# Forward stage of a four-layer spectral kernel: the last three of 16 groups take both channels in one matmul

**Profiler page.** How to read it: one execution, slowest core, us unless ns; L and a number is a source line. 1 busy time by engine, 2 the same in 40 slices (tenths; PEclk the granted TensorE clock), 3 DMA queues, 4 the chain that set the end, 5 groups by cost and what they waited for, 6 DMA issues and landing times. The chain is left out here.

```text
span 850.9 us, 20987 instructions; the slowest of 8 cores (836.7 to 850.9 us)
## 1 busy us (share of the span) xinstructions
PE 635.6 (75%) x8935; PEld 418.0 (49%) x8935; DVE 531.8 (62%) x1078; ACT 280.6 (33%) x467; POOL 286.2 (34%) x318
## 2 busy tenths in 40 slices
PE   8787887988546666656776656647899988989767
PEld 5666766865314444234444323335245343447656
DVE  2988776678635576475655486427989697734214
ACT  3555544422201110111111011013758675833111
POOL 5999884599998000000000000006312224100000
PEclk9999999988967787688678778768899999989898
DMA  8999996469899999999999999446684435533453
GB/s 262 324 342 334 335 325 224 177 185 326 294 337 342 344 342 342 342 341 327 340 348 346 335 339 345 177 127 193 148 181 100 115 75 149 154 113 90 113 157 143
DMA packets 47000, 211.31 MB, mean 248 GB/s; under 512 B 16488, under 2 KB 27080, under 8 KB 33468
## 3 DMA queue, kind: packets, MB, share of 16 engines
q1 hardware_dynamic: 39462, 199.83, 72.0%
q0 software_dynamic: 2528, 6.25, 2.8%
q10 hardware_dynamic: 4918, 3.89, 1.5%
HBM read 183.22 MB, written 9.44 MB: 226 GB/s over the span
## 5 line engine op out<-in xcount | busy, mean ns | idle before, releaser
L752 DVE TENSOR_TENSOR B_cross<-B_pm,L_diag 128x1024 f32<-128x1024 f32 x63 | 77.2, 1225 | 125.7 <-PE B_pm L820 124.2
L820 PE MATMUL B_pm<-L_w,B_sz 128*32 128x256 f32 x960 | 85.5, 516 | 67.5 <-DMA L_w<-in_L_conv_w 67.5
L820 PE MATMUL B_pm<-L_w,L_shared 128*32 128x256 f32 x1024 | 85.1, 492 | 55.0 <-DMA L_w<-in_L_conv_w 52.6
L644 POOL DMA_DIRECT2D K_im<-B_y x2 | 1.4, 680 | 278.4 <-ACT B_y L719 278.4
L521 PE MATMUL A_ph<-A_fh,L_once 128*64 128x68 f32 x2048 | 74.4, 227 | 24.2 <-issue 21.3
L820 PEld LDWEIGHTS B_pm<-L_w,B_sz 128*32 128x32 f32 x960 | 37.2, 139 | 106.3 <-issue 53.9
L521 PEld LDWEIGHTS A_ph<-A_fh,L_once 128*64 128x64 f32 x2048 | 72.2, 140 | 32.3 <-issue 23.8
L820 PEld LDWEIGHTS B_pm<-L_w,L_shared 128*32 128x32 f32 x1024 | 39.0, 135 | 93.0 <-issue 44.2
L757 DVE TENSOR_REDUCE B_r<-B_cross 128x128 f32<-128x1024 f32 x63 | 76.9, 1220 | 2.2
L413 POOL COPY L_once<-L_w 128x768 f32<-128x768 f32 (+2 forms) x60 | 71.2, 1236 | 10.5 <-PE A_ph L521 5.5
L1421 ACT ACTIVATE C_square<-C_wk,K_shut 128x2048 f32<-128x2048 f32 x32 | 63.1, 1993 | 7.4 <-DVE C_wk L1570 7.4
(11 more groups left out here) (207 smaller groups left out, 1095.4 us busy)
## 6 DMA issues: line engine op xcount, KB each, us to landing
L_w<-in_L_conv_w SPq DMA_DIRECT2D x56, 2048.0 KB, 27.3
L_w<-in_x SPq DMA_DIRECT2D x20, 1024.0 KB, 16.5
L_once<-in_x SPq DMA_DIRECT2D x12, 1024.0 KB, 13.9
L_w<-in_L_conv_w SPq DMA_DIRECT2D x20, 512.0 KB, 14.4
C_copies<-C_xt SPq DMA_DIRECT2D x40, 128.0 KB, 4.1
L_once<-in_L_conv_w SPq DMA_DIRECT2D x8, 512.0 KB, 8.6
C_four<-in_x_own SPq DMA_DIRECT2D x4, 1024.0 KB, 9.6
C_copies<-in_L_conv_W SPq DMA_DIRECT2D x2, 2048.0 KB, 9.2
```

The source lines that it names most:

```text
L752: dve.tensor_tensor(cross[:], P_m[half][:, :].rearrange("p (n b) -> p n b", b=8), l0.diag[:].unsqueeze(1).broadcast_to([128, 128, 8]), ALU ...
L820: ins = pe.matmul(P_m[half][kg * 32:kg * 32 + 32, at:at + 256], SZ[kw % 2][:, 2 * half + k2, hh * 4 + kg, 2 * s:2 * s + 2] .rearrange("p r ...
```

**Starting point.**

| | us |
|---|---|
| time, median of 3 runs (lowest to highest) | 855.56 (848.92 to 856.99) |
| profiled execution: its own time | 852.73 |
| profiled execution: span of the slowest core (all cores 836.7 to 850.9) | 850.9 |
| TensorE matmul busy | 635.6 (75%) |
| TensorE weight load busy | 418.0 (49%) |
| VectorE busy | 531.8 (62%) |
| ScalarE busy | 280.6 (33%) |
| GpSimd busy | 286.2 (34%) |
| DMA, mean over the span | 248 GB/s |

**Reference program.**

```python
# x: 64 x 64 x 64 positions (d, h, w), 32 channels, f32
x = x + spectral3d(_gn(x), w1..w4)     # layer 0: the change lies in its forward half
x = x + spline(_gn(x), grid, W)        # layer 1
x = x + binary_conv3x3(_gn(x), W, b)   # layer 2
x = x + spectral2d(_gn(x), W)          # layer 3

def _gn(v, G=16, eps=1e-5):            # per image and group of 2 channels
    m, s = mean(g), var(g)
    return (g - m) / sqrt(s + eps)

def spectral3d(x, ...):
    X = rfftn(x, s=(127, 127, 127))    # only 32 x 32 x 16 modes are kept
    ...                                # 32 x 32 channel mixing per mode, inverse transform
```

**Change tried.** Groups 13, 14 and 15 are transformed with one matmul each, whose stationary operand is both channels' 2 x 64 columns, in place of two matmuls of 64 columns. They lie in the third bank (groups 11 to 15). The waits of VectorE and TensorE for the statistics' tables (`s_stat_in`) go from ahead of the loop, and from step 1, to the first `deviations` and the first `means`, in step 9. (VectorE's first use of a table, `mine`, is there.)

```diff
+        WHOLE = range(13, 16)
...
             def deviations(q):
                 dve.wait_ge(st.s_pmean, q + 1)
-                if q >= 1:
+                if q == 0:
+                    dve.wait_ge(s_stat_in, 48)
+                else:
                     dve.wait_ge(st.s_dev2, q)
...
-            dve.wait_ge(s_stat_in, 48)
             for s in range(NP + 1):
...
                 for g in range(lo, hi):
+                    at = slice((g - lo) * width, (g - lo + 1) * width)
+                    if g in WHOLE:
+                        ins = pe.matmul(P_h[b][:, at], XN[n % 2][:, 2 * g:2 * g + 2].rearrange("p c w -> p (c w)"),
+                                        fh[:, :], start=True, stop=True)
+                        continue
                     for c2 in range(2):
-                        ins = pe.matmul(P_h[b][c2 * 64:c2 * 64 + 64, (g - lo) * width:(g - lo + 1) * width],
+                        ins = pe.matmul(P_h[b][c2 * 64:c2 * 64 + 64, at],
                                         XN[n % 2][:, 2 * g + c2], fh[:, :], start=True, stop=True, tile_position=(0, c2 * 64))
...
             def means(q):
                 pe.wait_ge(st.s_bn, st.BATCH * (q + 1))
-                if q >= 1:
+                if q == 0:
+                    pe.wait_ge(s_stat_in, 48)
+                else:
                     pe.wait_ge(st.s_own, 2 * q)
                     pe.wait_ge(st.s_dev, q)
...
-                if s == 1:
-                    pe.wait_ge(s_stat_in, 48)
```

**Estimate beforehand.** The prediction took the loading of x to bound most of the forward stage, and a chain of engines its end after about 124 us. Terms 0.7 + 1 + 0.5 = 2.2 us gave 853.4 us, range 846 to 860 us.

**Effect.** Run time went down by 1.2%.

The kernel after the change takes 845.20 us (median of 6 runs) against 856.58 us before (6 runs): a ratio of 0.9877, 95% interval 0.9842 to 0.9911, or 10.5 us (0.0123 x 856.58) less. Two of the six runs after the change (858.03 and 863.76 us), in which half of the chip ran at a lower clock, are in the median but not in the ratio. The profiled execution took 843.82 us, and the spans of its cores are 828.9 to 842.0 us (836.7 to 850.9 before).

A forecast was written before the change was run, and what follows sets the result against it.

The forecast's parts named there:

- the 1 us put on TensorE's idle "issue" time: Forward stage: TensorE's 21.3 us idle for "issue" may fall some 2 us with 9% fewer instructions; about 1 us counts.
- the 0.7 us for less TensorE work: Last six pairs of the forward stage: 6 fewer matmuls and weight loads per pair save 0 to 1.2 us, 0.7 summed.
- the 0.5 us for the moved waits: Start of the forward stage: VectorE's statistics may start up to 16.4 us earlier, given 0.5 us.
- Work taken from TensorE before 124 us becomes idle time: Forward stage until about 124 us: loading of x bounds it at 338 GB/s, so TensorE work saved there gains nothing.
- The prediction's opposite case: Forward stage: whole-width matmuls take 200 ns a group against 144, adding 0.17 us a pair; later buffer releases; ends at 861 us.
- What the stage gains is kept behind it: Depth stage: it waits for the forward stage's end, so the whole gain of 2.2 us is kept.

**Why the prediction had the direction right and the size wrong.**

The prediction was 853.4 us (846 to 860), 2.2 us faster, with a chance of 0.10 for over 1%. Measured were 845.2 us, 1.23% faster and just below the range.

The main cause: TensorE's instructions are fetched in blocks of 256, and while loads (x above all) fill the DMA engines the next block is there only some 7.3 us after the last one was entered, though its work takes 5.7 us. In the trace before, 84% of these blocks end in a halt, 1.73 us on average, always at the same instruction of the 256, also where the program has no wait, and each block moves one instruction packet of 16 KB. With half of each load left out, that packet started 5.6 us (mean) after the block's entry where the DMA engines were then at least 95% busy, and 2.5 us where they were under 80% busy. The change cuts a pair from 144 to 132 instructions, so the 32 pairs need 384 fewer, 1.5 blocks, 11 us at 7.3 us each. The forward stage's last height matmul came 7.1 us earlier and the kernel took 0.9877 of the time. A kernel that reached 132 instructions by leaving out one channel of those groups from the second pair on, with no wide matmul, took 0.9865 (0.9828 to 0.9901); the wide matmuls (128 columns) alone took 0.991.

The direction was right partly by luck. Of the 2.2 us, only the 1 us put on TensorE's idle "issue" time points at the cause; the 0.7 us for less TensorE work had the wrong sign, and no run shows the 0.5 us for the moved waits.

Point by point:

- *Work taken from TensorE before 124 us becomes idle time, since the DMA engines are full.* This step failed. The loads did run at full rate (338 GB/s before and 337 after from 60 to 80 us on core 1), and the last x landed at 129.5 us before the change and 131.1 us after it (mean of the cores). But TensorE did not keep up with them: its start of a pair fell behind the landing of that pair's x from 2 us at the seventh pair to 10.8 us at the last, against 3.1 us after the change. The changed kernel was 4 us ahead at the 13th pair and 5.6 us at the 25th, long before 124 us. The six buffers hid the lag: before the change they came free so late that fewer loads stood in the queue (14.5 us from issue to landing, median of the loads of x issued between 40 and 120 us on all cores, against 19.1 us after it). It came out as the last pairs' time.
- *TensorE's idle time put down to "issue", 21.3 us on one core, falls by 2 us, of which 1 us counts.* This is the mis-sized term. It fell to 4.2 us on that core, and the halts at every 256th instruction from 24.7 to 4.4 us (mean of the cores). They were taken for something in proportion to the number of instructions; they are the fetch time of a block less its work, 7.3 - 5.7 = 1.6 us. The sum of the halts shrank twice over: fewer blocks, and more work in each (6.9 us with the wide matmuls).
- *0 to 1.2 us of TensorE's own work saved, 0.7 in the sum.* Wrong in sign: the wide form took 270 ns a group against 144, 0.38 us more per pair. From the first to the last height matmul TensorE was busy 12.1 us longer, and the gaps between its matmuls fell by 19.2 us; the extra work filled time that it had spent waiting for instructions. The prediction's opposite case, wide matmuls one after another at 200 ns a group and an end at 861 us, had the longer work right and even too small a price; what it lacked was that the time was free.
- *The moved waits, 0.5 us.* Alone they gave a ratio of 1.001 (0.9975 to 1.0044). Whether they add 0.5 us on top of the wide matmuls can't be told from these runs.
- *What the stage gains is kept behind it.* Held: 7.1 us at the stage's last height matmul, 7.4 us at the first mixing matmul, 5.8 us at the last one.

Why the gain stopped at 7 us of stage rather than 11: on core 0 after the change GpSimd waited 10.5 us for x in 15 pieces between 17 and 136 us. With fewer instructions the loads themselves, some 335 GB/s without a break, come next, and TensorE follows them at 3 us. And work comes close too: 12 small instructions with 0.24 us of work per pair, added to the changed kernel, lengthened the stage by 10.1 us and brought the time back to 0.998 of before, with few halts; how much of that is their work and how much their number stays open.

The clock is not the main cause, though it moves along. A halt before the change (core 1):

```profile
84.00:86.00 2.00, 0.00 (x0) 0.00 (x0) 2.00 (x8) 0.04 (x1) 2.00 (x3) 1.00 0.94 328
86.00:88.00 2.00, 1.91 (x28) 1.88 (x29) 0.70 (x3) 0.49 (x1) 0.58 (x1) 0.60 1.06 348
88.00:90.00 2.00, 2.00 (x28) 1.97 (x26) 0.18 (x1) 0.70 (x3) 1.51 (x1) 0.55 0.91 303
90.00:92.00 2.00, 2.00 (x54) 1.87 (x48) 2.00 (x7) 1.65 (x5) 1.75 (x2) 1.00 1.01 336
```

After a 2.5 us halt (fields: window, length, busy us of PE, PEld, DVE, ACT and POOL, granted clock, DMA share, GB/s) the granted clock falls to 0.60 and 0.55, near the lower of its two levels (1.2 of 2.4 GHz), and 28 matmuls run in 2 us in place of 54. Such stretches made up 10.7 us of the first 150 us per core before and 1.7 us after. An estimate from these rows: 9 us fewer at half speed are worth 4.5 us at most. But TensorE's busy time grew by 12.1 us with the better clock in it, so the stage became shorter by its gaps alone. And the kernel that leaves out a channel still had 4.3 us of such stretches and gained as much.

The Trainium skill ("Runtime: NRT & Kernel Launch", section "Instruction fetch mechanics") states that an engine's instructions are refilled in blocks of 256 over a DMA queue of its own while the current block runs, and that crossing a block's border is mostly hidden. This case's trace agrees on the 256 (one packet of 16 KB and one halting place per 256 instructions); it does not on the hiding, with 1.73 us of halt at 84% of the borders while the DMA engines are full.

**What to carry to other kernels.**

Where TensorE's idle time is put down to "issue", count the instructions from one such gap to the next: if it is the same number each time, and a gap lies where the program has no wait, the engine is short of instructions, and fewer of them per unit of work helps even if each takes longer (here 270 ns in place of 144 per group gained 1.2%). A DMA share of 1.0 does not prove that loads bound the stage: follow how far the start of the work on a load lies behind its landing (here a lag that grew from 2 to 10.8 us). The trade should end where the work of a block fills its fetch time; with three of 16 groups it was 6.9 of 7.4 us (more groups were not tried).

**What the runs showed of the hardware.**

Two rows of blocks of 256 instructions late in the kernel before (core 1; fields as in the rows on the clock above), with the DMA engines nearly idle:

```profile
802.50:805.90 3.40, 2.49 (x142) 2.41 (x138) 0.00 (x0) 0.60 (x1) 0.00 (x0) 0.60 0.03 7
814.10:817.40 3.30, 3.08 (x127) 2.90 (x128) 0.00 (x0) 0.60 (x1) 0.00 (x0) 1.00 0.02 6
```

There TensorE passed 256 instructions in 3.3 to 3.4 us, and the fetch packet started about 1 us after the block's entry, against 4.9 us with full DMA engines. So the wait before the packet goes with what the data queues carry. Also, loads of x over 64 partitions instead of 128 moved half the bytes at 201 GB/s with the DMA engines at a share of 1.0, and some fetches under them took longer than under full loads (to the packet 5.6 against 4.9 us in the mean, while the medians are both 4.9); why was not tried.
